# Attention and FFN in one kernel on eight cores: the order of the weight casts, of the work behind the attention, and of the FFN pieces inside it

## The chip, the cores and the metric

The kernel runs on the eight cores of one Trainium2 chip. Every core computes its own 2048 of the 16384 tokens and runs the same program; nothing is exchanged. The metric is the device time of one execution, in microseconds, of the slowest core.

## The reference

```python
def attn(x, Wqkv, bqkv, Wout, bout):        # x: tokens x 2048 = tokens x 32 channels x 64
    qkv = einsum('nlck,cki->nlci', x.reshape(N, L, 32, 64), Wqkv) + bqkv
    q, k, v = split(qkv, 3)
    scores = einsum('nlcd,nled->nldce', q, k) / 64 ** 0.5
    attn = softmax(scores, axis=-1)          # over the 32 channels e, per token, d and c
    ctx = einsum('nldcm,nlcd->nldm', attn, v)
    return einsum('nlck,ko->nlco', ctx.transpose(0, 1, 3, 2), Wout) + bout

def ffn(x, w_gate, w_up, w_down):            # 2048 -> 8192 -> 2048
    return (silu(x @ w_gate.T) * (x @ w_up.T)) @ w_down.T

x = x + layernorm(attn(layernorm(x), ...))   # x: 4 x 4096 x 2048, float32
x = x + layernorm(ffn(layernorm(x), ...))
```

The attention mixes the 32 channels of one token with each other, element by element, so it is work for the vector engine; the FFN is three large matrix products.

## The kernel before

Each core has 16 chunks of T = 128 tokens. Four chunks make a window of W = 512 tokens. The attention goes by chunks, the FFN by windows. Features lie on the partitions, tokens along the free dimension. Compute is in bf16, sums are in float32.

`Plan` collects the instructions of five in-order queues (TensorE, VectorE, ScalarE, GpSimd, SyncE). A wait is attached to an instruction; whatever is queued behind it on that engine waits too. The order of the calls in Python is the order on each queue.

**The start.** GpSimd issues the loads of `wqkv` and `wout`, then `dma_xb(0)` and `dma_xb(1)`, the loads of the first two chunks of x (which cast from float32 to bf16). The FFN weights come as float32 and are cast by twelve DMAs from HBM to HBM, 2048 rows each, into `wgc`, `wuc` and `wdc`. They are on GpSimd's queue as well: `emit_cast` takes two from the list `CASTQ` at the top of every slot. A load of a later chunk, `dma_xb(c + 2)`, waits until `x2` of chunk c - 1 is written, since there are three buffers.

**The slots.** The loop from L593 runs c from -1 to 16. A slot c has these parts, in this order:

- `post_a` for chunk c - 1: the product of `ctx` with `Wout` and its move to `ao_sb`.
- the preparation of chunk c + 1: square, statistics by matmuls with ones, the scalar row (`ln_stats_math`), and its broadcast.
- the attention of chunk c, in steps j = 0 to 16. `emit_s(j)` multiplies q and k (L753, VectorE), `emit_exp(j)` is the exponential (L790, ScalarE), `emit_z` sums over e (L762 to L772, VectorE), `emit_rz` takes the reciprocal as ln and exp (L779, L782, ScalarE), and `emit_uP` multiplies by v and adds into `ctx_sb` (L316, L325, L334, VectorE). `es_sb` has two buffers, so S(j) runs beside exp of j - 1.
- at j = 3, behind z and rz, `post_b` for chunk c - 1: the layer norm of `ao_sb` and the residual sum `x2c_sb` (L680 to L686), the statistics of x2 (into `a2b2_w`), the write of `x2c_sb` to `x2h` in HBM (the spill, SyncE), after the fourth chunk of a window `emit_xn2prep`, and `dma_xb(c + 2)`.
- the normalisation (L822, L826) and QKV of chunk c + 1 (`qkv_chunk`).

**The FFN.** A window is cut in 114 atoms: 32 `gu` (gate and up for 128 hidden features: 16 matmuls of 128x512 into `gps`, 16 into `ups`, then three activations, L377 to L383, and two VectorE multiplies, L387 and L392), 16 `down` (32 matmuls into `dps`, moved by ScalarE at L431 in the first half and added by VectorE at L435 in the second), 32 `gu`, 16 `down`, `ln4`, `bc4`, and 16 `fin` (output rows). `gps`, `ups`, `dps` and each weight tile have two buffers; the weight loads are on SyncE. The atoms of window w run in the four slots of window w + 1, 29 to a slot, and those of the last window in slot 16, with no attention beside them. In slots 4 to 15 `pull(k)` emits the next k atoms: eight at j = 3, directly behind `post_b`, and two in each later step, between rz and `emit_uP`, and so ahead of exp(j).

**xn2prep.** It broadcasts the statistics row of the window (L549, L554), reads three of four chunks of x2 back from HBM into `xn2_sb`, 16 reads (L565) queued behind the spill but waiting only for the spill of the third chunk, copies the fourth chunk from `x2c_sb` (L575), and normalises with 32 VectorE operations (L582, L585). The first gate matmul of the window waits for the last of them.

Of the kernel before, what the change touches and what calls it, by code (L numbers as in the profile page):

```python
# [8 lines left out]
ALU = mybir.AluOpType  # L9
# [42 lines left out]
def build_program(max_slot=NC):  # L52
# [106 lines left out]
    _castd = {"g": (wgc, wgT), "u": (wuc, wuT), "d": (wdc, wdT)}  # L159

    def emit_cast(name_, s):
        dst_, src_ = _castd[name_]
        def fcache(g, dst_=dst_, src_=src_, s=s):
            return g.dma_start(out=dst_[s * 2048:(s + 1) * 2048, :],
                               in_=src_[s * 2048:(s + 1) * 2048, :])
# [379 lines left out]
    def emit_xn2prep(w):  # L545
# [15 lines left out]
        for k in range(NFT):  # L561
            def d_r(s, w=w, k=k):
                src = x2h.rearrange("(fp p) tok -> p fp tok", p=128)[
                    :, k:k + 1, w * W:w * W + 3 * T]
                return s.dma_start(  # L565
                    out=xn2_sb.ap()[:, k * W:k * W + 3 * T].unsqueeze(1),
                    in_=src)
# [4 lines left out]
        xcv = x2c_sb.ap().rearrange("p (f t) -> p f t", f=NFT)  # L572
        xnv = xn2_sb.ap().rearrange("p (f w) -> p f w", f=NFT)[
            :, :, 3 * T:4 * T]
        tcp = plan.op("V", lambda v, xnv=xnv, xcv=xcv: v.tensor_copy(  # L575
            out=xnv, in_=xcv),
            deps=dep("xn2_free") + [last[f"x2_{CPW * w + CPW - 1}"]], inc="V")
        last["x2c_free2"] = tcp
        tv = None
        for k in range(NFT):  # L580
            xn2r = xn2_sb.ap()[:, k * W:(k + 1) * W]
            tv = plan.op("V", lambda v, xn2r=xn2r: v.tensor_mul(  # L582
                out=xn2r, in0=xn2r, in1=a2bc_sb.ap()),
                deps=[trs[k], tcp, ab2bc], inc="V")
            tv = plan.op("V", lambda v, xn2r=xn2r: v.tensor_sub(  # L585
                out=xn2r, in0=xn2r, in1=b2bc_sb.ap()), deps=[tv], inc="V")
# [6 lines left out]
    for c in range(-1, min(max_slot, NC) + 1):  # L593
# [34 lines left out]
        def post_a():  # L628
            if 0 <= c - 1 < NC:
                cp = c - 1  # L630
                ctx_tok = last[f"ctx_{cp}"]
                te = None
                for grp in range(4):
                    b = next_mbank()
                    bank_dep = dep(f"pm{b}", "wout") + [ctx_tok]
                    tk = None
                    fst = True
                    for i in range(4):
                        mp = grp * 4 + i
                        for par in (0, 1):  # L640
                            m = 2 * mp + par
                            def fn(tn, m=m, i=i, b=b, par=par):
                                return tn.matmul(
                                    out=mps[b].ap()[64 * par:64 * par + 64,
                                                    i * T:(i + 1) * T],
                                    lhsT=wout_sb.ap()[:, 64 * par:64 * par + 64],
                                    rhs=ctx_sb.ap()[:, m * T:(m + 1) * T],
                                    start=True, stop=True,
                                    tile_position=(0, 64 * par),
                                    skip_group_check=True)  # L650
                            tk = plan.op("T", fn, deps=bank_dep if fst else (),
                                         inc="T" if (i == 3 and par == 1) else None)
                            fst = False
                    def fe(a, grp=grp, b=b):
                        return a.activation(
                            out=ao_sb.ap()[:, grp * 4 * T:(grp + 1) * 4 * T],
                            in_=mps[b].ap()[:, 0:4 * T], func=AF.Identity,
                            bias=bo_sb.ap()[:, 0:1])
                    d = [tk] + (dep("ao_free") if grp == 0 else [])
                    te = plan.op("A", fe, deps=d, inc="A")  # L660
                    last[f"pm{b}"] = te
                last["ao"] = te
                last[f"ctxdone_{cp}"] = te

        def post_b():
            if 0 <= c - 1 < NC:
                cp = c - 1
                tsq = plan.op("A", lambda a: a.activation(  # L668
                    out=sq_sb.ap(), in_=ao_sb.ap(), func=AF.Square),
                    deps=[last["ao"]] + dep("sq_free"), inc="A")  # L670
                b3, tm3 = ln_stats_mms(ao_sb, last["ao"], tsq)
                t3 = ln_stats_math(b3, tm3)
                tbc3 = ln_bcast(t3, ab3_sb, "ab3free")
                a3 = ab3_sb.ap()[:, 0:T].unsqueeze(1).broadcast_to([128, NFT, T])
                b3r = ab3_sb.ap()[:, T:2 * T].unsqueeze(1).broadcast_to([128, NFT, T])
                ao3 = ao_sb.ap().rearrange("p (f t) -> p f t", f=NFT)
                sq3 = sq_sb.ap().rearrange("p (f t) -> p f t", f=NFT)
                x23 = x2c_sb.ap().rearrange("p (f t) -> p f t", f=NFT)
                xb3 = xb_sb[cp % 3].ap().rearrange("p (f t) -> p f t", f=NFT)
                tv = plan.op("V", lambda v, sq3=sq3, ao3=ao3, a3=a3: v.tensor_tensor(  # L680
                    out=sq3, in0=ao3, in1=a3, op=ALU.mult),
                    deps=[tbc3, tm3], inc="V")
                tv = plan.op("V", lambda v, sq3=sq3, b3r=b3r: v.tensor_tensor(
                    out=sq3, in0=sq3, in1=b3r, op=ALU.subtract), deps=[tv],
                    inc="V")
                tv = plan.op("V", lambda v, x23=x23, xb3=xb3, sq3=sq3: v.tensor_tensor(  # L686
                    out=x23, in0=xb3, in1=sq3, op=ALU.add),
                    deps=[tv] + dep("x2c_free", "x2c_free2")
                    + [last[f"xb{cp}"]], inc="V")
                last["ao_free"] = tv  # L690
                last["ab3free"] = tv
                last[f"x2_{cp}"] = tv
                tsq = plan.op("A", lambda a: a.activation(
                    out=sq_sb.ap(), in_=x2c_sb.ap(), func=AF.Square),
                    deps=[tv], inc="A")
                b2, tm2 = ln_stats_mms(x2c_sb, tv, tsq)
                last["sq_free"] = tm2
                t2 = ln_stats_math(b2, tm2)
                cl2 = cp % CPW
                tcp = plan.op("V", lambda v, cl2=cl2: v.tensor_copy(  # L700
                    out=a2b2_w.ap()[0:1, cl2 * T:(cl2 + 1) * T],
                    in_=ab_row.ap()[0:1, 0:T]), deps=[t2] + dep("a2b2free"),
                    inc="V")
                tcp = plan.op("V", lambda v, cl2=cl2: v.tensor_copy(
                    out=a2b2_w.ap()[0:1, W + cl2 * T:W + (cl2 + 1) * T],
                    in_=ab_row.ap()[0:1, T:2 * T]), deps=[tcp], inc="V")
                last["abrow_free"] = tcp
                if cl2 == CPW - 1:
                    last[f"a2b2_{cp // CPW}"] = tcp
                def d_s(s, cp=cp):  # L710
                    dst = x2h.rearrange("(fp p) tok -> p fp tok", p=128)[
                        :, :, cp * T:(cp + 1) * T]
                    return s.dma_start(out=dst, in_=x2c_sb.ap().rearrange(
                        "p (f t) -> p f t", f=NFT))
                ts = plan.op("S", d_s, deps=[tv], inc="Dxw")
                last["x2c_free"] = ts
                last[f"spill_c{cp}"] = ts
                if cp % CPW == CPW - 1:
                    last[f"spill_w{cp // CPW}"] = ts
# [4 lines left out]
            if 2 <= c + 2 < NC:  # L724
                dma_xb(c + 2)
# [257 lines left out]
```

How the kernel before makes its waits and increments, by code:

```python
    def run_stream(eng_handle, name):  # L847
        hw = {k: 0 for k in sems}
        for fn, waits, inc in plan.ops[name]:
            for s, v in waits:
                if v > hw[s]:
                    eng_handle.wait_ge(sems[s], v)
                    hw[s] = v
            inst = fn(eng_handle)
            if inc is not None:
                inst.then_inc(sems[inc], 16 if inc.startswith("D") else 1)
        for s in qsems.get(name, ()):
            v = plan.counts.get(s, 0)
            if v > hw.get(s, 0):
                eng_handle.wait_ge(sems[s], v)
                hw[s] = v
        return hw
# [18 lines left out]
        @block.sync  # L881
        def _(sync):
            hw = run_stream(sync, "S")
            if out_final and hw.get("Do", 0) < out_final:
                sync.wait_ge(sems["Do"], out_final)
```

## Time and profile before

| | us |
|---|---|
| median of two runs | 6245.49 |
| the two runs | 6144.6 and 6346.37 |
| the profiled execution | 6144.14 |
| its span, slowest core | 6142.2 |
| its span, fastest core | 6116.6 |

All times below are from the profiled execution, on its slowest core, counted from the start of the span. How its parts are read: the page gives busy time over the whole span, which is a mean over stages that have different limits. The windows give the same for a stretch. The timeline gives instructions in order of time, merged where an engine repeats the same one without a gap; a bracket names the idle time before the first of them and what ended it. The work around the attention is best read from the starts of S (L753), one in each step.

### The profile page before, as it was taken

To read this page: it belongs to the slowest core of one execution; us is meant where nothing else is said; L and a number is where in the kernel's file an instruction comes from. 1 tells how busy PE (TensorE), PEld (TensorE's weight loads), DVE (VectorE), ACT (ScalarE), POOL (GpSimd) and SP (SyncE) were. 2 spreads that over 40 slices of the span, in tenths; PEclk is the share of its full clock that TensorE was granted. 3 is DMA by queue.
4 is the path that set the end of the run, shared out by engine and by line. 5 is a ranking of instruction groups with operands and counts; after the bars stand their busy time and mean duration, and the time that the engine had idled before them with its cause. 6 is when DMAs were issued, how large, how long until landed. Compare 5 with 4: busy or idle time off the path is not lost.

```text
span 6142.2 us, 47439 instructions; the slowest of 8 cores (6116.6 to 6142.2 us)
## 1 busy us (share of the span) xinstructions
PE 3165.0 (52%) x15285; PEld 1482.0 (24%) x15536; DVE 3236.0 (53%) x3684; ACT 2053.4 (33%) x2953; POOL 16.5 (0%) x34
## 2 busy tenths in 40 slices
PE   1001011583939550483857750186675842299993
PEld 0000010232414220232323320132333320144441
DVE  5556667574555637466464736656464745610112
ACT  3324244243343412344243322334243432221210
POOL 0000000000000000000000000000000000000000
PEclk9965555796969775696978875597887966599996
DMA  9999958331414121230413221141332311244442
GB/s 114 108 111 112 110 59 89 109 108 45 146 34 134 54 70 40 65 131 26 146 55 116 90 70 34 27 135 62 103 103 79 117 52 45 65 152 136 158 139 80
DMA packets 177940, 556.82 MB, mean 91 GB/s; under 512 B 49568, under 2 KB 65952, under 8 KB 174496
## 3 DMA queue, kind: packets, MB, share of 16 engines
q1 hardware_dynamic: 171840, 442.60, 22.2%
q0 software_dynamic: 5856, 111.18, 16.2%
q8 instruction: 127, 2.08, 0.1%
q14 instruction: 117, 0.96, 0.1%
HBM read 639.73 MB, written 125.83 MB: 125 GB/s over the span
## 4 chain that ended last, share of the span: by engine, by line
DVE 34%; PE 28%; issue 14%; ACT 13%; DMA 8%; another core or an unknown queue 2%; DVEq 1%; SPq 0%; ACTq 0%; POOL 0%; POOLq 0%
PE dps L419 11%; DVE es_sb L325 9%; PE gps L357 8%; PE ups L367 7%; DVE ctx_sb L334 7%; DVE zs_sb L768 5%; DVE zs_sb L762 5%; DMA wd_sb<-wdc 4%; ACT kd_sb L266 2%; DMA x2s_sb<-x2h 2%; ACT m_sb L383 1%; ACT e_sb L380 1%; ACT e_sb L377 1%; ACT v_sb L303 1%
## 5 line engine op out<-in xcount | busy, mean ns | idle before, releaser
L357 PE MATMUL gps<-xn_sb,wg_sb 128*128 128x512 bf16 x4008 | 968.9, 394 | 259.0 <-DVE gated_sb L392 150.0
L419 PE MATMUL dps<-gated_sb,wd_sb 128*128 128x512 bf16 x4013 | 911.4, 381 | 90.9 <-DMA wd_sb<-wdc 64.7
L790 ACT ACTIVATE es_sb<-es_sb 128x4096 bf16<-128x4096 bf16 x256 | 922.1, 3602 | 19.6 <-DVE es_sb L753 19.6
L367 PE MATMUL ups<-xn_sb,wu_sb 128*128 128x512 bf16 x4016 | 920.3, 379 | 4.2
L779 ACT ACTIVATE rz_sb<-zf_sb 128x128 bf16<-128x128 bf16 x256 | 79.2, 309 | 2156.2 <-DVE zf_sb L772 2156.2
L253 PE MATMUL mps<-xn_sb,wqkv_sb 128*128 128x128 bf16 x512 | 72.4, 302 | 1407.9 <-DVE xn_sb L826 1356.7
L387 DVE TENSOR_TENSOR t_sb<-m_sb,gps 128x512 bf16<-128x512 bf16 x256 | 176.2, 688 | 1035.6 <-ACT m_sb L383 1029.5
L753 DVE TENSOR_TENSOR es_sb<-q_sb,kd_sb 128x4096 bf16<-128x4096 bf16 x256 | 585.0, 2290 | 37.6 <-ACT q_sb L303 13.6
L325 DVE TENSOR_TENSOR es_sb<-es_sb,u_sb 128x4096 bf16<-128x4096 bf16 x256 | 586.9, 2292 | 28.3 <-DVE u_sb L316 2.3
L357 PEld LDWEIGHTS gps<-xn_sb,wg_sb 128*128 128x128 bf16 x4096 | 408.4, 101 | 790.8 <-issue 354.7
L334 DVE TENSOR_TENSOR ctx_sb<-ctx_sb,es_sb 128x4096 bf16<-128x4096 bf16 x240 | 550.1, 2292 | 25.3 <-DVE es_sb L325 0.5
L419 PEld LDWEIGHTS dps<-gated_sb,wd_sb 128*128 128x128 bf16 x4096 | 389.6, 98 | 612.0 <-issue 181.7
L367 PEld LDWEIGHTS ups<-xn_sb,wu_sb 128*128 128x128 bf16 x4096 | 400.8, 98 | 483.3
L762 DVE TENSOR_TENSOR zs_sb<-es_sb 128x2048 bf16<-128x2048 bf16 x256 | 312.2, 1220 | 183.8 <-ACT es_sb L790 183.8
L768 DVE TENSOR_TENSOR zs_sb<-zs_sb 128x1024 bf16<-128x1024 bf16 (+2 forms) x768 | 360.9, 470 | 82.0 <-DVE zs_sb L768 2.8
L253 PEld LDWEIGHTS mps<-xn_sb,wqkv_sb 128*128 128x128 bf16 x512 | 45.8, 129 | 1437.9 <-issue 1437.9
L377 ACT ACTIVATE e_sb<-gps 128x512 f32<-128x512 f32 x256 | 151.6, 592 | 693.2 <-PE gps L357 683.8
L193 PE MATMUL mps<-sq_sb,ones_c 128*1 128x128 bf16 x768 | 85.8, 301 | 489.8 <-ACT sq_sb L668 474.2
L206 DVE TENSOR_SCALAR st_sb<-mps 1x128 f32<-1x128 f32 x48 | 13.4, 279 | 605.3 <-PE mps L193 605.3
L392 DVE TENSOR_TENSOR gated_sb<-t_sb,ups 128x512 bf16<-128x512 bf16 x256 | 176.2, 688 | 84.8 <-PE ups L367 71.1
L435 DVE TENSOR_TENSOR y_sb<-y_sb,dps 128x512 bf16<-128x512 bf16 x64 | 43.9, 686 | 319.3 <-PE dps L419 319.3
L193 PEld LDWEIGHTS mps<-sq_sb,ones_c 128*1 128x1 bf16 x768 | 73.9, 118 | 501.9 <-issue 501.9
(85 smaller groups left out, 1884.0 us busy)
## 6 DMA issues: line engine op xcount, KB each, us to landing
wg_sb<-wgc SPq DMA_DIRECT2D x256, 512.0 KB, 3.6
wu_sb<-wuc SPq DMA_DIRECT2D x256, 512.0 KB, 3.7
wd_sb<-wdc SPq DMA_DIRECT2D x256, 512.0 KB, 3.4
wgc<-wgH POOLq DMA_DIRECT2D x4, 8192.0 KB, 218.9
wuc<-wuH POOLq DMA_DIRECT2D x4, 8192.0 KB, 294.5
wdc<-wdH POOLq DMA_DIRECT2D x4, 8192.0 KB, 122.8
yT<-outs_sb SPq DMA_DIRECT2D x64, 256.0 KB, 2.9
xb_sb<-xH POOLq DMA_DIRECT2D x16, 512.0 KB, 9.5
```

What stands on the lines that cost most here:

```text
L325: tp = plan.op("V", lambda v, s3=s3, ub=ub: v.tensor_tensor(out=s3, in0=s3, in1=ub, op=ALU.mult), deps=[tu], inc="V")
L334: tg = plan.op(eng, lambda g, buf=buf: g.tensor_add(out=ctx_sb.ap(), in0=ctx_sb.ap(), in1=buf.ap()), deps=[tp, last[f"ctxadd_{c}_{j - 1}"] ...
L357: return tn.matmul(out=gps[pb].ap(), lhsT=wg_sb[pb].ap()[:, ft * 128:(ft + 1) * 128], rhs=xn2_sb.ap()[:, ft * W:(ft + 1) * W], start=(ft = ...
L367: return tn.matmul(out=ups[pb].ap(), lhsT=wu_sb[pb].ap()[:, ft * 128:(ft + 1) * 128], rhs=xn2_sb.ap()[:, ft * W:(ft + 1) * W], start=(ft = ...
L377: ta = plan.op("A", lambda a, pb=pb: a.activation(out=e1_sb.ap(), in_=gps[pb].ap(), func=AF.Exp, scale=-1.0), deps=[tgate] + dep("e1free") ...
L387: tv = plan.op("V", lambda v, pb=pb: v.tensor_mul(out=t1_sb[pb].ap(), in0=m_sb[pb].ap(), in1=gps[pb].ap()), deps=[ta, tgate] + dep(f"t1fre ...
L392: tv = plan.op("V", lambda v, hs=hs, pb=pb: v.tensor_mul(out=gated_sb.ap()[:, hs * W:(hs + 1) * W], in0=t1_sb[pb].ap(), in1=ups[pb].ap()), ...
L419: return tn.matmul(out=dps[pb].ap(), lhsT=wd_sb[wb].ap()[:, sh * 128:(sh + 1) * 128], rhs=gated_sb.ap()[:, ht * W:(ht + 1) * W], start=(ht ...
L753: v.tensor_tensor(out=s3, in0=qb, in1=k3, op=ALU.mult), deps=d, inc="V")
L762: tz = plan.op("V", lambda v, buf=buf: v.tensor_add(out=zs_sb.ap(), in0=buf.ap()[:, 0:16 * T], in1=buf.ap()[:, 16 * T:32 * T]), deps=[last ...
L768: tz = plan.op("V", lambda v, ww=ww: v.tensor_add(out=zs_sb.ap()[:, 0:ww], in0=zs_sb.ap()[:, 0:ww], in1=zs_sb.ap()[:, ww:2 * ww]), deps=[t ...
L790: ta = plan.op("A", lambda a, buf=buf: a.activation(out=buf.ap(), in_=buf.ap(), func=AF.Exp, scale=0.125), deps=[last[f"s_{c}_{j}"]], inc="A")
```

## The change

The change has four parts.

1. All twelve casts are emitted ahead of `dma_xb(0)` and `dma_xb(1)`, in the order gate, up, down for each quarter. Before, two were emitted at the top of each slot, behind the loads of x.
2. `post_a` and `post_b` with `xn2prep` and `dma_xb(c + 2)` both stand at the top of the slot, ahead of the preparation of chunk c + 1. Before, `post_b` stood at j = 3.
3. The atoms are pulled one by one: one between `emit_uP(j - 1)` and `emit_exp(j)`, and one behind `emit_exp(j)`, from step 0 on.
4. `xn2prep` reads all four chunks from HBM, after the last spill of the window has landed; the copy from `x2c_sb` goes.

The body of `post_a` and `post_b` is the same but for its place. The diff, cut to its core:

```diff
-    _castd = {"g": (wgc, wgT), "u": (wuc, wuT), "d": (wdc, wdT)}
-
-    def emit_cast(name_, s):
-        dst_, src_ = _castd[name_]
-        def fcache(g, dst_=dst_, src_=src_, s=s):
...
-        last[f"wc{name_}{s}"] = plan.op("G", fcache, inc=f"Dwc{name_}{s}")
-
-    CASTQ = [("g", 0), ("u", 0), ("g", 1), ("u", 1), ("g", 2), ("u", 2),
-             ("g", 3), ("u", 3), ("d", 0), ("d", 1), ("d", 2), ("d", 3)]
+    for s in range(4):
+        for name_, dst_, src_ in (("g", wgc, wgT), ("u", wuc, wuT),
+                                  ("d", wdc, wdT)):
+            def fcache(g, dst_=dst_, src_=src_, s=s):
+                return g.dma_start(out=dst_[s * 2048:(s + 1) * 2048, :],
+                                   in_=src_[s * 2048:(s + 1) * 2048, :])
+            last[f"wc{name_}{s}"] = plan.op("G", fcache, inc=f"Dwc{name_}{s}")
...
                 src = x2h.rearrange("(fp p) tok -> p fp tok", p=128)[
-                    :, k:k + 1, w * W:w * W + 3 * T]
+                    :, k:k + 1, w * W:(w + 1) * W]
...
-            d = dep("xn2_free") + [last[f"spill_c{CPW * w + CPW - 2}"]]
+            d = dep("xn2_free") + [last[f"spill_w{w}"]]
...
-        tcp = plan.op("V", lambda v, xnv=xnv, xcv=xcv: v.tensor_copy(
-            out=xnv, in_=xcv),
-            deps=dep("xn2_free") + [last[f"x2_{CPW * w + CPW - 1}"]], inc="V")
-        last["x2c_free2"] = tcp
...
-        for _ in range(2):
-            if CASTQ:
-                emit_cast(*CASTQ.pop(0))
-
-        if 0 <= c < NC:
-            post_a()
...
-        def post_a():
-            if 0 <= c - 1 < NC:
...
-        def post_b():
-            if 0 <= c - 1 < NC:
...
+        if 0 <= c - 1 < NC:
+            cp = c - 1
+            ctx_tok = last[f"ctx_{cp}"]
...
+        if 0 <= c - 1 < NC and (c - 1) % CPW == CPW - 1:
+            emit_xn2prep((c - 1) // CPW)
+
+        if 2 <= c + 2 < NC:
+            dma_xb(c + 2)
...
                 if j >= 1:
                     emit_z(j - 1)
                     emit_rz(j - 1)
-                if j == 3:
-                    post_b()
-                if j >= 3:
-                    pull(8 if j == 3 else 2)
                 if j >= 1:
                     emit_uP(c, j - 1)
+                pull(1)
                 if j < NJ:
                     emit_exp(j)
-        else:
-            post_a()
-            post_b()
+                pull(1)
```

## Rows read from the trace of the kernel before

**Rows 1.** the page, its first row: the span of the slowest core

```profile
span 6142.2 us, 47439 instructions; the slowest of 8 cores (6116.6 to 6142.2 us)
```

**Rows 2.** stage windows: us, busy us by engine (count), granted clock, DMA share, GB/s

```profile
1830.00:2179.00 349.00, 230.81 (x1103) 107.87 (x1120) 201.65 (x223) 133.14 (x194) 0.47 (x1) 0.82 0.28 91
...
5330.00:6142.00 812.00, 680.87 (x3046) 300.16 (x3108) 141.54 (x237) 142.21 (x232) 0.00 (x0) 0.93 0.40 134
```

**Rows 3.** timeline of GpSimd: start us, us, engine, line, operation, destination<-source, count

```profile
5.94 0.60 POOL L175 DMA_DIRECT2D xb_sb<-xH  x1
```

**Rows 4.** the tile xb_sb: issue to landing, us, over its 16 loads

```profile
DMA to landing us min/median/max: 7.4/9.5/333.7
```

**Rows 5.** a window while casts run, columns as in rows 2

```profile
24.50:340.00 315.50, 29.33 (x229) 19.82 (x230) 164.74 (x162) 109.20 (x190) 0.00 (x0) 1.00 1.00 110
```

**Rows 6.** the chain that ended last: start us, us, what

```profile
2.72 21.77 DMA xb_sb<-xH
...
268.51 71.16 another core or an unknown queue
```

**Rows 7.** VectorE's waits: who waited for what, us, times, longest us

```profile
DVE x2c_sb L686 <- DMA x2h<-x2c_sb: 30.1, 1, 30.1
```

**Rows 8.** timeline of VectorE in attention slots, and the last slot's last product

```profile
840.39 4.47 DVE L753 TENSOR_TENSOR es_sb<-q_sb,kd_sb 128x4096 bf16<-128x4096 bf16 x2
...
896.35 2.29 DVE L753 TENSOR_TENSOR es_sb<-q_sb,kd_sb 128x4096 bf16<-128x4096 bf16 x1
...
907.86 2.29 DVE L753 TENSOR_TENSOR es_sb<-q_sb,kd_sb 128x4096 bf16<-128x4096 bf16 x1
...
1043.37 1.22 DVE L822 TENSOR_TENSOR xn_sb<-xb_sb,ab_sb 128x2048 bf16<-128x2048 bf16 x1
...
1073.09 4.47 DVE L753 TENSOR_TENSOR es_sb<-q_sb,kd_sb 128x4096 bf16<-128x4096 bf16 x2
...
5306.93 2.29 DVE L334 TENSOR_TENSOR ctx_sb<-ctx_sb,es_sb 128x4096 bf16<-128x4096 bf16 x1
```

**Rows 9.** timeline of a mixed slot: S(3), first gate, S(4), one step, S(5)

```profile
1811.66 2.29 DVE L753 TENSOR_TENSOR es_sb<-q_sb,kd_sb 128x4096 bf16<-128x4096 bf16 x1
...
1842.38 5.14 PE L357 MATMUL gps<-xn_sb,wg_sb 128*128 128x512 bf16 x15 [8.96 <-DMA wg_sb<-wgc]
...
1905.21 2.29 DVE L753 TENSOR_TENSOR es_sb<-q_sb,kd_sb 128x4096 bf16<-128x4096 bf16 x1
...
1913.58 0.60 ACT L377 ACTIVATE e_sb<-gps 128x512 f32<-128x512 f32 x1
...
1915.79 0.69 DVE L387 TENSOR_TENSOR t_sb<-m_sb,gps 128x512 bf16<-128x512 bf16 x1 [0.70 <-ACT m_sb L383]
...
1922.30 2.29 DVE L753 TENSOR_TENSOR es_sb<-q_sb,kd_sb 128x4096 bf16<-128x4096 bf16 x1
```

**Rows 10.** timeline of TensorE in down atoms

```profile
1528.15 24.75 PE L419 MATMUL dps<-gated_sb,wd_sb 128*128 128x512 bf16 x110 [0.32 <-DMA wd_sb<-wdc]
```

**Rows 11.** timeline of post_b in a mixed slot, its first and its last operation

```profile
1473.53 1.89 ACT L668 ACTIVATE sq_sb<-ao_sb 128x2048 bf16<-128x2048 bf16 x1
...
1492.15 0.18 DVE L704 COPY a2b_w<-ab_row 1x128 bf16<-1x128 bf16 x1
```

**Rows 12.** timeline of xn2prep on VectorE, first multiply and last subtraction

```profile
1127.13 0.43 DVE L582 TENSOR_TENSOR xn_sb<-xn_sb,a2bc_sb 128x512 bf16<-128x512 bf16 x1 [2.62 <-DMA xn_sb<-x2h]
...
1140.77 0.43 DVE L585 TENSOR_TENSOR xn_sb<-xn_sb,b2bc_sb 128x512 bf16<-128x512 bf16 x1
```

**Rows 13.** DMA issues by line: count, KB each, median us to landing

```profile
x2h<-x2c_sb SPq DMA_DIRECT2D x16, 512.0 KB, 4.4
...
xn_sb<-x2h SPq DMA_DIRECT2D x64, 96.0 KB, 2.6
```

**Rows 14.** two windows of mixed steps, columns as in rows 2

```profile
1932.00:1949.00 17.00, 16.64 (x63) 6.81 (x64) 12.46 (x14) 7.67 (x9) 0.00 (x0) 0.82 0.33 106
...
2717.00:2734.00 17.00, 13.47 (x62) 6.00 (x62) 12.45 (x14) 7.72 (x9) 0.00 (x0) 1.00 0.37 120
```

More of the change, by code:

```diff
@@ L563, in d_r @@
                 src = x2h.rearrange("(fp p) tok -> p fp tok", p=128)[
-                    :, k:k + 1, w * W:w * W + 3 * T]
+                    :, k:k + 1, w * W:(w + 1) * W]
                 return s.dma_start(
-                    out=xn2_sb.ap()[:, k * W:k * W + 3 * T].unsqueeze(1),
+                    out=xn2_sb.ap()[:, k * W:(k + 1) * W].unsqueeze(1),
                     in_=src)
-            d = dep("xn2_free") + [last[f"spill_c{CPW * w + CPW - 2}"]]
+            d = dep("xn2_free") + [last[f"spill_w{w}"]]
             if k >= 4:
@@ L583, in emit_xn2prep @@
                 out=xn2r, in0=xn2r, in1=a2bc_sb.ap()),
-                deps=[trs[k], tcp, ab2bc], inc="V")
+                deps=[trs[k], ab2bc], inc="V")
             tv = plan.op("V", lambda v, xn2r=xn2r: v.tensor_sub(
@@ L626, in pull @@
                     emit_fin(a[1], a[2])
-        def post_a():
-            if 0 <= c - 1 < NC:
[L630 to L663, printed above, removed]
@@ L665, in post_b @@
-        def post_b():
-            if 0 <= c - 1 < NC:
[L667 to L719, printed above, removed]
-            if 0 <= c - 1 < NC and (c - 1) % CPW == CPW - 1:
-                emit_xn2prep((c - 1) // CPW)
-            if 2 <= c + 2 < NC:
-                dma_xb(c + 2)
@@ new lines, in build_program, with fn, fe, d_s @@
+        if 0 <= c - 1 < NC:
+            cp = c - 1
+            ctx_tok = last[f"ctx_{cp}"]
+            te = None
+            for grp in range(4):
+                b = next_mbank()
+                bank_dep = dep(f"pm{b}", "wout") + [ctx_tok]
+                tk = None
+                fst = True
+                for i in range(4):
+                    mp = grp * 4 + i
+                    for par in (0, 1):
+                        m = 2 * mp + par
+                        def fn(tn, m=m, i=i, b=b, par=par):
+                            return tn.matmul(
+                                out=mps[b].ap()[64 * par:64 * par + 64,
+                                                i * T:(i + 1) * T],
+                                lhsT=wout_sb.ap()[:, 64 * par:64 * par + 64],
+                                rhs=ctx_sb.ap()[:, m * T:(m + 1) * T],
+                                start=True, stop=True,
+                                tile_position=(0, 64 * par),
+                                skip_group_check=True)
+                        tk = plan.op("T", fn, deps=bank_dep if fst else (),
+                                     inc="T" if (i == 3 and par == 1) else None)
+                        fst = False
+                def fe(a, grp=grp, b=b):
+                    return a.activation(
+                        out=ao_sb.ap()[:, grp * 4 * T:(grp + 1) * 4 * T],
+                        in_=mps[b].ap()[:, 0:4 * T], func=AF.Identity,
+                        bias=bo_sb.ap()[:, 0:1])
+                d = [tk] + (dep("ao_free") if grp == 0 else [])
+                te = plan.op("A", fe, deps=d, inc="A")
+                last[f"pm{b}"] = te
+            last["ao"] = te
+            last[f"ctxdone_{cp}"] = te
+            tsq = plan.op("A", lambda a: a.activation(
+                out=sq_sb.ap(), in_=ao_sb.ap(), func=AF.Square),
+                deps=[last["ao"]] + dep("sq_free"), inc="A")
+            b3, tm3 = ln_stats_mms(ao_sb, last["ao"], tsq)
+            t3 = ln_stats_math(b3, tm3)
+            tbc3 = ln_bcast(t3, ab3_sb, "ab3free")
+            a3 = ab3_sb.ap()[:, 0:T].unsqueeze(1).broadcast_to([128, NFT, T])
+            b3r = ab3_sb.ap()[:, T:2 * T].unsqueeze(1).broadcast_to([128, NFT, T])
+            ao3 = ao_sb.ap().rearrange("p (f t) -> p f t", f=NFT)
+            sq3 = sq_sb.ap().rearrange("p (f t) -> p f t", f=NFT)
+            x23 = x2c_sb.ap().rearrange("p (f t) -> p f t", f=NFT)
+            xb3 = xb_sb[cp % 3].ap().rearrange("p (f t) -> p f t", f=NFT)
+            tv = plan.op("V", lambda v, sq3=sq3, ao3=ao3, a3=a3: v.tensor_tensor(
+                out=sq3, in0=ao3, in1=a3, op=ALU.mult),
+                deps=[tbc3, tm3], inc="V")
+            tv = plan.op("V", lambda v, sq3=sq3, b3r=b3r: v.tensor_tensor(
+                out=sq3, in0=sq3, in1=b3r, op=ALU.subtract), deps=[tv],
+                inc="V")
+            tv = plan.op("V", lambda v, x23=x23, xb3=xb3, sq3=sq3: v.tensor_tensor(
+                out=x23, in0=xb3, in1=sq3, op=ALU.add),
+                deps=[tv] + dep("x2c_free") + [last[f"xb{cp}"]], inc="V")
+            last["ao_free"] = tv
+            last["ab3free"] = tv
+            last[f"x2_{cp}"] = tv
+            tsq = plan.op("A", lambda a: a.activation(
+                out=sq_sb.ap(), in_=x2c_sb.ap(), func=AF.Square),
+                deps=[tv], inc="A")
+            b2, tm2 = ln_stats_mms(x2c_sb, tv, tsq)
+            last["sq_free"] = tm2
+            t2 = ln_stats_math(b2, tm2)
+            cl2 = cp % CPW
+            tcp = plan.op("V", lambda v, cl2=cl2: v.tensor_copy(
+                out=a2b2_w.ap()[0:1, cl2 * T:(cl2 + 1) * T],
+                in_=ab_row.ap()[0:1, 0:T]), deps=[t2] + dep("a2b2free"),
+                inc="V")
+            tcp = plan.op("V", lambda v, cl2=cl2: v.tensor_copy(
+                out=a2b2_w.ap()[0:1, W + cl2 * T:W + (cl2 + 1) * T],
+                in_=ab_row.ap()[0:1, T:2 * T]), deps=[tcp], inc="V")
+            last["abrow_free"] = tcp
+            if cl2 == CPW - 1:
+                last[f"a2b2_{cp // CPW}"] = tcp
+            def d_s(s, cp=cp):
+                dst = x2h.rearrange("(fp p) tok -> p fp tok", p=128)[
+                    :, :, cp * T:(cp + 1) * T]
+                return s.dma_start(out=dst, in_=x2c_sb.ap().rearrange(
+                    "p (f t) -> p f t", f=NFT))
+            ts = plan.op("S", d_s, deps=[tv], inc="Dxw")
+            last["x2c_free"] = ts
+            if cp % CPW == CPW - 1:
+                last[f"spill_w{cp // CPW}"] = ts
```

5 lines of the change are left out of this document (removed).

## The prediction

> **What bounds the kernel now.** I read four views. The page's span [rows 1] and the stage windows come first: in a slot that mixes attention and FFN, TensorE is busy 231 of 349 us and VectorE 202, so neither bounds it alone and they are used by turns; the last 812 us are FFN alone, with TensorE at 84% [rows 2]. Second, GpSimd's queue and the landing of what it issues: x0 and x1 go out before the casts of the weights, x2 behind four casts, at 5.94 us [rows 3], and it took 333.7 us to land where the median is 9.5 us [rows 4]. Third, VectorE's timeline, where one step of attention (S, z, u, product, ctx) takes 11.51 us with no gap to speak of, and a slot of attention alone 232.7 us [rows 8]. Fourth, the same timeline in a mixed slot, where step 3 holds a block of eight FFN atoms and the later steps two each [rows 9]. So attention slots are bound by VectorE, blocks of atoms by TensorE, and mixed steps by the loop VectorE - ScalarE - VectorE.
>
> **The start.** Before, x0 has landed at 24.5 us (2.72 + 21.77 [rows 6]). After, twelve casts stand ahead of it in the same queue. Cost of one: x2, issued at 5.94, landed at 339.6; x0 and x1 with wqkv had landed by 24.5, so four casts took 315 us, 78.8 us each [rows 3, 4, 6]. The other bound: the queue moves 110 GB/s with its engines fully busy [rows 5], and a cast of 8192 KB (8.39 MB) at that rate is 76.3 us. Twelve are 915 to 945 us; I take 78 us, 936 us. All of it is exposed: the first statistics, the first QKV and everything behind them wait for x0. No other work exists.
> Two waits go in return. The slot that needs x2 stood 71.2 us until it landed [rows 6], and the write of x2c once waited 30.1 us for its spill, which shared the engines with casts [rows 7]. After the change no cast is left in flight by then. Net start: +936 - 71 - 30 = +835 us. Casting earlier helps nothing: FFN begins after S(0) of slot 4 at 1073 us [rows 8], which is later than 12 x 78 us, and among VectorE's and TensorE's waits none names a cast.
>
> **post_b goes to the top of the slot.** Its chain (square, statistics, broadcast, x2c, square, statistics, copies) runs from 1473.53 to 1492.33, 18.8 us, with VectorE mostly idle, at step 3 [rows 11]. At the top it is just as exposed, because S(0) is queued behind it on VectorE. ScalarE is free for the next chunk's square a little before that chain ends (three small VectorE operations end it), so about 1 us a slot is saved: -15 us for 15 slots. The spill and its queued weight loads on SyncE move with it. Today the weight loads stand behind the spill and the first gate matmul waits 8.96 us for them, in the block [rows 9], within the 63 us below; after, they land under the chain and the next chunk's statistics. That gain is in the next part's first step.
>
> **xn2prep.** Reads now wait for the last spill to land: 4.4 us, then 2.6 us for a read [rows 13], about 7.8 us after x2c is written with two issues. The second half of post_b's chain, some 9 of its 18.8 us, and the broadcasts lie between x2c and the first multiply in any case, so the first read is in time; later reads come four at a time about every 3 us, while VectorE needs 3.4 us for four rows. Today that first multiply itself waited 2.62 us for its read [rows 12], beside casts. The copy of the last quarter (0.7 us) goes. Bounds 0 to +6 us for each of 4 windows; I take +1 each. Three windows let the next chunk's statistics start under VectorE's 14 us of multiplies, -5 us each. Together -11 us.
>
> **The atoms.** Before: step 3 takes eight. S(3) starts at 1811.66 and S(4) at 1905.21 [rows 9]: 93.6 us, less the step's own 11.5 and post_b's 18.8, leaves 63.2 us for eight atoms with attention standing still. The later 10.5 steps take two each; 1905.21 to 1922.30 is 17.1 us, 5.6 over the plain step: 58.5 us. Sum 122 us for 29 atoms. Check: S(0) of slot 4 at 1073.09 to the end of slot 15 at 5309.2 is 4236 us. Plain, this is 11 slots of 232.7, 203 for the last (840.39 to 1043.37 [rows 8]), 13 less for a slot end without preparation of the next chunk, and three xn2preps of 17.3 (from 2.62 and a copy of 0.67 before 1127.13 to 1141.2 [rows 12]): 2802 us. The atoms therefore add 1434 us, 119.5 a slot, 478 a window.
> After, one atom stands before exp(j) and one behind it, in steps 0 to 14. VectorE's order in a step is S, z, u, product, ctx (11.5 us), then the pairs of multiplies of A and of B. ScalarE, after rz, does A's three, exp (3.6 us), and B's three. From the start of B's first activation to B's first multiply is 2.2 us (1913.58 to 1915.79 [rows 9]). rz is done 6.3 us into the step, A's three end at 8.4, exp at 12.0, B's multiply starts at 14.2, and its two end at 15.8 us. The step is 15.8 us, 4.3 over plain, against 17.1 before: exp now hides under u, product and ctx with A, and only B sticks out. TensorE needs 7.2 us for an atom's 32 matmuls (110 in 24.75 us [rows 10]), 14.4 to 14.8 for a pair; so it stays under the gate pairs and just sets the pace of the down pairs: +3.3 us, as VectorE has almost nothing to do there.
> Step 0 must start cold: gate at the lower clock about 5.4 us as at 1842.38 (15 in 5.14 us [rows 9]), then a pair of atoms, S(1) 17.5 us after S(0) against 2.4: +15. A gate slot: 15 + 13 x 4.3 + 1.6 = 72.5 us for 29 atoms. That saves 47 of 119.5. The slots with downs in them save about 43 each (down pairs are a little cheaper in both orders, and a change of kind costs a late weight load). The slot with ln4 and the outputs keeps those as they are, with the same neighbours on VectorE, and saves on its first eight downs: 63 us less 15 + 3 x 3.3 and some loss at ln4, 33. Sum of a window 166; three windows -498 us. The fourth window stands alone at the end in both [rows 2] and doesn't change.
>
> **Sum.** 6142 span (6144.1 for the execution, which is the lower of the two runs shown, 6144.6; the median, 6245.5, lies 101 above) + 835 - 15 - 11 - 498 = 6455 against 6144. I say 6450 us.
>
> **Where the terms may fail.** The start is bounded within 30 us. The atoms' term is the soft one. From below: nothing given back. From above: TensorE's and ScalarE's part hides wholly, and only the 2.8 us of VectorE in a gate pair (4 x 0.69) stays, 1.5 us less in 12 x 13 steps: 234 us, 6220.
>
> **The clock.** Mixed steps hold the granted clock at 1.00, the level of 2.4 GHz, with TensorE busy 13.5 of 17 us; in another it was 0.82, and the same work took 16.6 us [rows 14]. By these rows the new step, at most 14.4 of 15.8 us busy, mostly keeps the upper level, and a dip costs a microsecond or so. A rule speaks against it: the Trainium skill, "TensorE: Matmul & The Clock Gate", The HAM clock gate, says that the half rate is the default state and only activity releases it, so a loop with regular gaps may fall back. What it would cost is the third rival.
>
> **Rivals.**
> First, the start costs as said and the slots give nothing back: the new step is no shorter than the old (dips of the clock, weights late behind one another), and what the block loses is lost in steps 0 to 3 as well. 6144 + 835 - 26 = 6950 us. For it: TensorE has up to 91% of each step to fill, with one pair of buffers. Against: the same loop at 79% shows idle TensorE between pairs. 0.09; halfway cases (6650 to 6900) 0.08.
> Second, the other side: x0 does not stand behind the casts, because the queue serves them together or faster. The point from which it decides: the rest of the sum is -625 us (-71 - 30 - 26 - 498), so it would be even at a delay of 625 us, that is a rate of 161 GB/s instead of 110. With no delay at all it is 5520 us. Against: the row of 333.7 us shows the order, and the engines were full. 0.03.
> Third, the clock falls to 1.2 GHz in mixed steps. A pair then takes about 29 us (twice 14.4), 13 us more in some 13 steps of 12 slots: about +2000, 8450 us. 0.03. The rule named above would make it so; the row of 1.00 speaks against.
> Fourth, more is given back than forecast, up to the bound of 6220: 0.05.
> Main case: my forecast, 6450, with its own range 6340 to 6600: 0.72.
>
> **How the numbers follow.** The range takes my forecast's own range and as much of the halfway cases and the larger gain as leaves 2 in 10 out: 6310 to 6680. The chances count 2%, about what a measurement of this kernel can tell from no change. 2% above 6144 is 6267. Faster by over 2% only with the second rival, and a little of the unknown: 0.04. Within 2%: the far end of the fourth: 0.05. Slower: 0.91.
>
> **What would show it.** x0 lands at 940 to 975 us and all engines are idle until then; S(0) to S(0) in attention slots stays 231 to 233 us, with no wait of 71; S to S in gate steps is near 15.8 us; mixed slots last about 300 to 320 us instead of about 350 [rows 2]; the last stage stays 812 us. Wrong if x0 lands before 650 us, or if mixed steps exceed 17 us, or if a mixed step's granted clock falls to 0.50.

## The result and the profile after

| | us |
|---|---|
| executions compared, changed kernel | 6414 to 6432 (5 runs) |
| executions compared, kernel before | 6140 to 6151 (4 runs) |
| ratio of these | 1.042, 95% interval 1.036 to 1.048 |
| profiled execution, changed kernel | 6431.6, span 6430.0 |
| median of all runs, changed kernel | 6572.9 (11 runs) |

The median stands 141 us above the profiled execution because in seven of its eleven runs the cores of a die got a lower clock and took longer; everything below compares executions, or the cores of a die, without that. The forecast was 6450, the profiled execution took 6431.6.

The page of the changed kernel begins with the span and, in 40 slices of 161 us, the busy tenths of each engine and the clock.

```profile
span 6430.0 us, 47520 instructions; the slowest of 8 cores (6397.8 to 6430.0 us)
...
PE   0000000110119696961396968606877865099993
...
DVE  0000007668667655756585657475856665720112
...
PEclk9999999755559787975697979757978877599996
DMA  9999980000014232421242423213333322144442
```

The lines for the other engines are left out. For six slices only the DMA engines work. Then four slots of attention alone run with the DMA engines nearly idle. The row on the loads of x, from the view of that tile, and the row of who waited for them:

```profile
  DMA xb_sb<-xH: 944.8, 1
...
DMA to landing us min/median/max: 8.7/10.2/940.0
```

The longest landing is 940.0 us, where it was 333.7 us before [rows 4]. Stage windows of the changed kernel (us; busy us of TensorE, its weight loads, VectorE, ScalarE, GpSimd, with counts; then granted clock, DMA share, GB/s): the start, one mixed slot with the same atoms as the one in [rows 2], and the last stage.

```profile
24.00:944.00 920.00, 0.00 (x0) 0.00 (x0) 0.00 (x0) 0.00 (x0) 0.00 (x0) 1.00 1.00 109
2491.00:2787.00 296.00, 229.81 (x1122) 106.98 (x1122) 200.05 (x224) 132.03 (x193) 0.53 (x1) 0.87 0.35 107
5618.00:6430.00 812.00, 685.86 (x3108) 300.56 (x3108) 140.73 (x236) 142.29 (x232) 0.00 (x0) 0.92 0.41 135
```

The mixed slot holds the same work, 230 us of TensorE and 200 us of VectorE, in 296 us where it was 349. In windows of 812 us at the end of both kernels TensorE is busy for about the same time, 686 and 681 us. The borders of the stages, from VectorE's timeline: the first operation of the first QKV input, the end of slot 3, and the last product of slot 15.

```profile
953.65 1.22 DVE L792 TENSOR_TENSOR xn_sb<-xb_sb,ab_sb 128x2048 bf16<-128x2048 bf16 x1 [1.17 <-ACT ab_sb L232]
...
1861.45 1.22 DVE L792 TENSOR_TENSOR xn_sb<-xb_sb,ab_sb 128x2048 bf16<-128x2048 bf16 x1
...
5594.79 2.29 DVE L330 TENSOR_TENSOR ctx_sb<-ctx_sb,es_sb 128x4096 bf16<-128x4096 bf16 x1
```

Against the kernel before, read at the same borders (its spans by [rows 1] and [rows 8], its first QKV input at 33.6 us), this gives the whole difference in us:

| stretch | before | after | difference |
|---|---|---|---|
| start to the first QKV input | 33.6 | 953.7 | +920 |
| slots 0 to 3 | 1009.8 | 907.8 | -102 |
| slots 4 to 15 | 4265.9 | 3735.6 | -530 |
| last window | 832.9 | 832.9 | 0 |

### The profile page after: what moved, and what is told of

It reads as the page before. It is cut to its first block, busy times and chain, and to the rows that moved or that the text cites. A ratio compares the mean times of both kernels' runs of the same rounds, so it can differ in the third digit from the quotient of the medians.

```text
span 6430.0 us, 47520 instructions; the slowest of 8 cores (6397.8 to 6430.0 us)
## 1 busy us (share of the span) xinstructions
PE 3181.9 (49%) x15536; PEld 1480.1 (23%) x15536; DVE 3219.5 (50%) x3680; ACT 2043.2 (32%) x2953; POOL 16.4 (0%) x34
## 4 chain that ended last, share of the span: by engine, by line
PE 29%; DVE 27%; another core or an unknown queue 15%; issue 11%; ACT 11%; DMA 6%; DVEq 1%; SPq 0%; ACTq 0%
PE dps L415 11%; PE gps L353 9%; PE ups L363 7%; DVE es_sb L321 6%; DVE zs_sb L743 4%; DVE es_sb L728 4%; DMA wd_sb<-wdc 3%; DVE zs_sb L737 3%; DVE ctx_sb L330 3%; ACT kd_sb L262 2%; DMA x2s_sb<-x2h 2%; PE mps L189 1%; ACT v_sb L299 1%; ACT q_sb L299 1%
## 5 line engine op out<-in xcount | busy, mean ns | idle before, releaser
L353 PE MATMUL gps<-xn_sb,wg_sb 128*128 128x512 bf16 x4096 | 951.2, 386 | 100.7 <-DVE gated_sb L388 85.4
L415 PE MATMUL dps<-gated_sb,wd_sb 128*128 128x512 bf16 x4096 | 946.6, 391 | 77.0 <-DMA wd_sb<-wdc 43.1
L181 PE MATMUL mps<-xb_sb,ones_c 128*1 128x128 bf16 x256 | 25.5, 277 | 946.9 <-DMA xb_sb<-xH 944.8
L181 PEld LDWEIGHTS mps<-xb_sb,ones_c 128*1 128x1 bf16 x256 | 22.7, 110 | 949.7 <-issue 949.7
```

The costliest lines, as they stand in the source:

```text
L353: return tn.matmul(out=gps[pb].ap(), lhsT=wg_sb[pb].ap()[:, ft * 128:(ft + 1) * 128], rhs=xn2_sb.ap()[:, ft * W:(ft + 1) * W], start=(ft = ...
L415: return tn.matmul(out=dps[pb].ap(), lhsT=wd_sb[wb].ap()[:, sh * 128:(sh + 1) * 128], rhs=gated_sb.ap()[:, ht * W:(ht + 1) * W], start=(ht ...
```

## The experiments

Each kernel is the one named, with the edit shown, cut to its core. Edits leave the computed values as they are. A time is that of one execution where no second is given. The runs come from several chips, and these differ: the kernel before took 6140 to 6151 us on the first, 6116 to 6132 in most of its executions beside the casts-by-slot, casts-first, block and pairs kernels, 6137 beside the held block, and 6148 to 6157 beside the kernels with six casts ahead, with three loads first and with casts tied to spills. So between groups a difference of 20 to 30 us can't be told from one between chips.

### The casts alone, taken out and put in

Two kernels take the start apart from the rest. The first, from the changed kernel:

```diff
-    (all twelve casts ahead of dma_xb(0))
+        for _ in range(2):            # top of each slot c, from -1
+            if CASTQ:
+                emit_cast(*CASTQ.pop(0))
```

> The changed kernel with one part undone: the casts are again two a slot behind the loads of x. Theory (the start delay is the place of x0 in the queue, 920 us, less 102 us of waits that come back with casts under the first slots): 6431 - 920 + 102 = 5613 us, x0 lands near 24 us, mixed slots stay 296 to 335 us. Rival (part of the mixed slots' gain exists because all casts were done before): mixed slots go back towards 345 us and the time is 5700 to 6100 us. Rival (the delay is bandwidth and not order): x0 still lands hundreds of us late.

Measured: 5613.5 us (5615.1 in a second execution), against the 5613 expected. Mixed slots lasted 296 to 337 us. So the gain in the mixed slots doesn't need the casts to be done before. That the time agrees to 1 us is luck: the waits in the first slots came back as 133 us and not 102, and slots 4 to 15 took 3708.0 us against 3735.6, of which some 20 us are a lower clock in one slot of the changed kernel's profiled execution (see below, "The clock"). The second, from the kernel before, has only all casts ahead of x0.

> The kernel before with nothing changed but the casts, all twelve ahead of x0. Theory: 6144 + 920 - 102 = 6962 us, x0 lands near 944 us, no wait for x2 and none for the spill. If the parts of the change don't add up, the time lies more than 60 us from it.

Measured: 6946.4 us, 16 from the expected 6962; the longest landing of x was 931.3 us. The two halves of the change add up, within what the chips differ by.

### Half of the casts ahead

```diff
+    for _ in range(6):
+        emit_cast(*CASTQ.pop(0))
     dma_xb(0)
     dma_xb(1)
+    dma_xb(2)
+    while CASTQ:
+        emit_cast(*CASTQ.pop(0))
...
-        if 2 <= c + 2 < NC:
+        if 3 <= c + 2 < NC:
             dma_xb(c + 2)
```

> The changed kernel with six casts ahead of the loads of x0, x1 and x2, and six behind them: half the dose. Theory (the delay is linear in the casts ahead, 77 us each): x0 lands near 484 us, 460 earlier; the first spill, issued near 700 us, stands beside the other casts until they end near 955 us, so the next write of x2c waits some 30 us: 6431 - 460 + 30 = about 6000 us. Rival (the delay has a fixed part, such as one long setup of the queue): x0 lands well off 484 us.

Measured: 5957.6 us. The view of the tile of x gives the landing:

```profile
DMA to landing us min/median/max: 7.5/9.4/485.9
```

With 12, 6 and 0 casts ahead, the first load is there after 944.8, 485.7 and 24 us: 77 us for each of the first six casts, 76.5 for each of the second six. The delay is linear, and no fixed part shows. The wait of 30 us for a spill did not come: that spill was issued at 741 us and took 220 us to land, less than a slot. This is 30 of the 42 us under the expectation; the mixed slots were 19 us shorter as well (3716.8 against 3735.6), which again is about the slot with the lower clock.

### The atoms, in three steps

These keep the changed kernel's start, and place the atoms in other ways. First, the old placing:

```diff
                     emit_rz(j - 1)
+                if j >= 3:
+                    pull(8 if j == 3 else 2)
                 if j >= 1:
                     emit_uP(c, j - 1)
-                pull(1)
                 if j < NJ:
                     emit_exp(j)
-                pull(1)
```

> The changed kernel (post_b at the top, casts first) with the old placing of the atoms: eight at step 3, two in each later step, between rz and u. Theory (the mixed slots' gain of 530 us comes from the atoms' placing): 6431 + 400 to 500 = 6830 to 6930 us, up to 9 us a slot less than the full gain back, since the weights now land ahead of the block. Rival (the gain comes from post_b's move, which lets weights land early and the statistics run without a stall): under 6520 us.

Measured: 6768.7 us, and 6771.4 on another chip. That is 337 us over the changed kernel: neither the 400 to 500 of the theory nor the rival's under 90. Against the kernel with only the casts moved it is 178 us less. So 170 to 180 us of the gain in the mixed slots come with `post_b`'s move, while the atoms stand in the block. Second, pairs from step 0 on, both ahead of exp:

```diff
+                pull(2)
                 if j >= 1:
                     emit_uP(c, j - 1)
-                pull(1)
                 if j < NJ:
                     emit_exp(j)
-                pull(1)
```

> The changed kernel with the atoms spread from step 0, two a step, but both between rz and u, ahead of exp, as the old pairs stood. It separates the block from the place of exp. Theory (both count): a gate step takes 17.1 us instead of 15.2, about 1.9 us in 96 steps of two gate atoms and less in the others: 6431 + 180 to 230 = 6610 to 6660 us. Rival (the block alone made the loss, since its 63 us leave attention standing): 6430 to 6460 us. Rival (the place of exp alone): 6830 us or more.

Measured: 6579.9 us, 148 over the changed kernel and 189 under the block. Both the block and the place of exp count. The place of exp came out under the 180 to 230 us expected, in part because the changed kernel's profiled execution holds the slot with the lower clock. The borders of slots 4 to 15 on VectorE's timeline, in the kernel with only the casts moved, the one with the block, and this one, in this order:

```profile
1854.05 1.22 DVE L814 TENSOR_TENSOR xn_sb<-xb_sb,ab_sb 128x2048 bf16<-128x2048 bf16 x1
...
6109.36 2.29 DVE L330 TENSOR_TENSOR ctx_sb<-ctx_sb,es_sb 128x4096 bf16<-128x4096 bf16 x1
```

```profile
1847.89 1.22 DVE L792 TENSOR_TENSOR xn_sb<-xb_sb,ab_sb 128x2048 bf16<-128x2048 bf16 x1
...
5933.14 2.29 DVE L330 TENSOR_TENSOR ctx_sb<-ctx_sb,es_sb 128x4096 bf16<-128x4096 bf16 x1
```

```profile
1854.32 1.22 DVE L791 TENSOR_TENSOR xn_sb<-xb_sb,ab_sb 128x2048 bf16<-128x2048 bf16 x1
...
5740.10 2.29 DVE L330 TENSOR_TENSOR ctx_sb<-ctx_sb,es_sb 128x4096 bf16<-128x4096 bf16 x1
```

The twelve slots take 4257.6, 4087.5 and 3888.1 us, and 3735.6 in the changed kernel. So in this order of steps moving `post_b` (with `xn2prep` and its edit) brought 170 us, breaking up the block 199, and putting exp between the atoms 152, or about 170 without the lower clock in one slot. Another order, with the atoms spread while `post_b` stays at step 3, was not run; it might divide the 522 us in another way.

### What moving post_b brings

The prediction took `post_b` to be just as exposed at the top. On VectorE it is: slots 0 to 3, which have no atoms, took 909.4 us with the casts alone moved, and 907.0 with `post_b` moved too, under 1 us a slot less. TensorE's timeline of the block kernel shows the rest, in a slot whose S(0) starts at 2580.54 and S(3) at 2606.38:

```profile
2581.06 6.00 PE L353 MATMUL gps<-xn_sb,wg_sb 128*128 128x512 bf16 x16
...
2586.89 3.62 PE L363 MATMUL ups<-xn_sb,wu_sb 128*128 128x512 bf16 x16
2590.35 3.62 PE L353 MATMUL gps<-xn_sb,wg_sb 128*128 128x512 bf16 x16
2593.80 3.62 PE L363 MATMUL ups<-xn_sb,wu_sb 128*128 128x512 bf16 x16
...
2616.67 5.26 PE L353 MATMUL gps<-xn_sb,wg_sb 128*128 128x512 bf16 x16 [19.25 <-DVE gated_sb L388]
```

Two whole atoms run during steps 0 to 2, as far as the two buffers reach, and then TensorE waits 19 us for VectorE to free one. With `post_b` at step 3, its statistics matmuls and its spill stood ahead of these atoms in the queues of TensorE and SyncE. To price that, the last kernel of this group holds the slot's first atom back until S(3) is done (gate and down atoms alike; the diff shows the gate's wait, on top of the block of eight):

```diff
+                if j == 3:
+                    last["hold"] = last[f"s_{c}_3"]
                 if j >= 3:
                     pull(8 if j == 3 else 2)
...
-        first = [tg, last[f"xn2_{w}"]] + dep(f"gufree{pb}")
+        first = [tg, last[f"xn2_{w}"]] + dep(f"gufree{pb}", "hold")
```

> As e3_block_of_eight, but TensorE may start the slot's first atom only when S(3) is done, so that it can't run two atoms ahead during steps 0 to 2 as e3's trace shows it does. Weights still land early. Theory (moving post_b to the top paid 15 us a slot because its matmuls and its spill no longer stand ahead of the first atoms: about half by TensorE running ahead and half by the weights): S(3) to S(4) grows from 59.7 to about 67 us, 12 slots, 6769 + 90 = 6860 us, between e3 and e2 (6946). Rival (running ahead brings nothing, since VectorE and ScalarE take the atoms up one by one anyway): 6769 us, within 20.

Measured: 6866.4 us against 6771.4 for the block kernel beside it, 95 us or 7.9 a slot. Its timeline:

```profile
2622.42 2.29 DVE L728 TENSOR_TENSOR es_sb<-q_sb,kd_sb 128x4096 bf16<-128x4096 bf16 x1
2625.24 5.18 PE L353 MATMUL gps<-xn_sb,wg_sb 128*128 128x512 bf16 x15 [28.06 <-DVE es_sb L728]
```

The first gate matmul now stands behind S(3), after 28 us of idle TensorE, in every one of the twelve slots. So 95 us of the 170 are TensorE running ahead (105 by slots 4 to 15 alone, 4188.7 against 4083.4). For the remaining 65 to 75 us the kernel with only the casts moved has a candidate in the same slot, the wait for weights behind `post_b`'s spill:

```profile
2648.81 6.49 PE L353 MATMUL gps<-xn_sb,wg_sb 128*128 128x512 bf16 x16 [5.18 <-DMA wg_sb<-wgc]
```

In nine of its twelve mixed slots the first atom waits so for weights, 2.5 to 7.3 us, 46 us in all; in the other three it waits for `xn2prep`. In the held kernel no first atom waits for weights. So these 46 us fit the larger part of the rest; no run isolates them, and 20 to 30 us stay open.

### The waits in the first slots, and a kernel that beats both

With the casts by slot, 133 us of waits stand in slots 1 and 2 of the first kernel above: 49 for x2 and 84 for a spill. The next kernel is that one, with x2 loaded ahead of the casts too:

```diff
     dma_xb(0)
     dma_xb(1)
+    dma_xb(2)
```

> The kernel e1_casts_by_slot with x2 loaded ahead of the casts as well. Theory (a spill issued while casts are outstanding lands only when they have drained, near 640 us): the wait of 49 us for x2 goes, but the next write of x2c is reached that much earlier and waits that much longer for the spill; 5600 to 5625 us, no gain. Rival (the two waits are independent, and the spill takes a fixed time): 5613 - 49 = 5564 us.

Cores 4 to 7 of its profiled execution took 5621 to 5639 us (all eight 5593 to 5612 before the edit, on a chip on which the kernel before is about 25 us faster), so no gain. VectorE's wait on such a core:

```profile
DVE x2c_sb L672 <- DMA x2h<-x2c_sb: 143.7, 1, 143.7
```

The 49 us for x2 are gone, and the wait for the spill grew from 84 to 144 us. The spill beside outstanding casts lands when they have drained (see the last section). So the casts were tied to the spills, with x2 still loaded first:

```diff
+        if c == -1:
+            for _ in range(3):
+                emit_cast(*CASTQ.pop(0))
...
             dma_xb(c + 2)
+        if c >= 1:
+            for i in range(3):
+                if CASTQ:
+                    emit_cast(*CASTQ.pop(0), deps=[last["x2c_free"]])
```

> As e6_three_x_first, but three casts at the start and three more behind the landing of each of the first three spills, so that no spill has casts ahead of it. Theory: both waits of the first slots go, 5613 - 49 - 84 = 5480 us, up to 20 more where the last casts run into the first FFN slot. Rival (the loads of x still stand behind three casts of 230 us and are late): 5550 to 5700 us.

Measured: 5514 to 5530 us, ratio to the kernel before 0.895 (0.890 to 0.900). The numbers are five executions and the ratio's 95% interval. GpSimd's timeline shows the order working: the three casts of a slot go out when the spill has landed, for which GpSimd waits 4.64 us here.

```profile
280.81 0.56 POOL L176 DMA_DIRECT2D xb_sb<-xH  x1 [274.81 <-DVE x2c_sb L673]
286.01 0.56 POOL L164 DMA_DIRECT2D wuc<-wuH  x1 [4.64 <-DMA x2h<-x2c_sb]
```

It is 35 to 50 us over the expectation, of which up to 25 can be the chip. Three casts fill a slot almost exactly, so each later spill still meets the tail of the last ones: GpSimd waits 13.7 and 21.8 us for the next two. The last three casts run until the first window's `xn2prep`, which then waits for its reads:

```profile
DVE xn_sb L576 <- DMA xn_sb<-x2h: 26.9, 3, 23.4
```

That slot is 23 us longer than with the casts by slot. The last kernel has the old `xn2prep` on top of it (three of four chunks read, no wait for the last spill, a copy of the fourth).

> As e8_casts_behind_spills, but with the old xn2prep (three of four chunks read, without waiting for the last spill, and a copy of the fourth from x2c_sb). It measures the last part of the change. Theory of the prediction: the same within 10 us of e8 (the first read is in time in either form, each of four windows 0 to 6 us apart). Rival (the reads that wait for the spill hold up the normalisation and the weights queued behind them): 20 to 60 us faster than e8.

Measured: 5518 us, ratio 0.895 (0.891 to 0.899), the same within 10 us. Here the first multiply waits 19.5 us for its read instead of 23.4. So the last part of the change is worth less than 10 us either way, and no run tells it from nothing.

## Why the prediction was right, point by point

The sum of 6455 us counts from 6144 us; from the 6142 with which it opens it would be 6453. This changes nothing.

**The start.** Predicted 936 us, measured 920. x0 landed at 944.8 instead of 24.5 us, 76.7 us a cast. Of the two bounds the rate of the queue, 110 GB/s in [rows 5], was the close one (76.3 us). The 78.8 us from x2's landing had other traffic in it. In the kernel before, from 24.5 to 340 us, the queue of the casts moved 34.64 MB (packets, MB, share of the 16 engines), and four casts are 33.55:

```profile
q0 software_dynamic: 1276, 34.64, 100.3%
```

Half a dose gave half the delay.

**The waits that go.** Predicted -101 us, measured -102 over slots 0 to 3. No wait for x2 or for a spill is left there.

**The mixed slots.** Predicted -524 us for all three parts in them (-15, -11, -498), measured -530, or about -550 without the slot with the lower clock. The sum was right and the split was not. Moving `post_b` was put at -15, with the early weights counted among the atoms' gain ("That gain is in the next part's first step") and TensorE's running ahead of S(3) not named at all; taken by itself it brought 170 with the block still in place. The atoms were put at -498, reckoned from the kernel before, and brought 352 from there. So the two terms overlap: the -498 was measured against a block that `post_b`'s move had already made cheaper. By kind of slot the sum holds: the first to fourth slot of a window became 57, 39, 49 and 32 us shorter (mean of three windows), where the terms give about 52, 44, 44 and 34; the 39 would be about 45 without the lower clock.

**The step.** Predicted 15.8 us, measured 15.2. From the changed kernel's timeline of one step:

```profile
2018.82 2.28 DVE L728 TENSOR_TENSOR es_sb<-q_sb,kd_sb 128x4096 bf16<-128x4096 bf16 x1
...
2025.00 0.58 ACT L373 ACTIVATE e_sb<-gps 128x512 f32<-128x512 f32 x1
...
2026.93 3.60 ACT L765 ACTIVATE es_sb<-es_sb 128x4096 bf16<-128x4096 bf16 x1
...
2030.44 0.58 ACT L373 ACTIVATE e_sb<-gps 128x512 f32<-128x512 f32 x1
...
2032.63 0.69 DVE L383 TENSOR_TENSOR t_sb<-m_sb,gps 128x512 bf16<-128x512 bf16 x1 [1.03 <-ACT m_sb L379]
2033.42 0.69 DVE L388 TENSOR_TENSOR gated_sb<-t_sb,ups 128x512 bf16<-128x512 bf16 x1
2034.03 2.28 DVE L728 TENSOR_TENSOR es_sb<-q_sb,kd_sb 128x4096 bf16<-128x4096 bf16 x1
```

The order is as worked out: A's activations, exp, B's, and VectorE idles only 1.03 us before B's first multiply. The sum had spaced the activations by about 0.4 us too much: B's begin 11.6 us into the step and not 12.0, and VectorE's operations follow each other a little faster. Steps with a down pair took 14 to 16 us where the clock was 1.00, as in the sum. Some kinds of step passed the 17 us that the prediction named as a sign of being wrong, and none speaks against the mechanism: step 0 (16 to 18 us, as in the sum), the step with the change from down to gate atoms (25 to 29 us, 22.0 before), the step with `ln4` (44 to 45 us in both kernels), and steps with output rows (16.5 to 18.5 us, 15.8 to 17.7 before), a loss of under 1 us each that the sum left out. The last kind is the down steps of one slot at a lower clock, below.

**The clock.** In the gate steps it held. Two windows of such steps:

```profile
2004.00:2021.00 17.00, 15.77 (x74) 6.96 (x73) 14.22 (x14) 7.62 (x9) 0.00 (x0) 1.00 0.43 125
2021.00:2038.00 17.00, 15.76 (x74) 6.96 (x72) 14.13 (x16) 7.62 (x9) 0.00 (x0) 1.00 0.49 139
```

TensorE is busy 15.8 of 17 us and the granted clock is 1.00, its level of 2.4 GHz. The gaps left, 1.2 us, didn't bring the lower level. So the third rival, a fall to 1.2 GHz in these steps, did not come about. In stretches without a matmul the granted clock differs and costs nothing: it reads 1.00 from 24 to 944 us, and 0.50 from 3000 to 3100, in steps with output rows (0.50 in such steps of the kernel before too). The Trainium skill, "TensorE: Matmul & The Clock Gate", The HAM clock gate, says that the throttled state is the default and activity lifts it; the steps with output rows agree, the start does not, and the gate steps, with TensorE busy 93% of the time, don't test it.

Elsewhere the clock did cost time. In the second mixed slot of the profiled execution, with down pairs, cores 0 to 3 had a granted clock of 0.81, between the two levels, and cores 4 to 7 had 1.00. The same window on core 1 (the slowest core) and on core 4:

```profile
2292.00:2352.00 60.00, 59.27 (x227) 24.51 (x227) 36.80 (x31) 16.73 (x18) 0.00 (x0) 0.81 0.37 123
...
2292.00:2352.00 60.00, 56.51 (x253) 24.17 (x257) 40.11 (x37) 21.00 (x20) 0.00 (x0) 1.00 0.43 141
```

TensorE is busy without a pause on core 1 and does 227 matmuls where core 4 does 253. From S(0) to S(0) the slot took 317 to 320 us on cores 0 to 3 and 297 to 300 on cores 4 to 7; in the kernel with the casts by slot it took 295 to 297 on all eight. So about 20 us of the 6431.6 are this, and a dip in the clock cost more than the "microsecond or so" of the prediction, since a down pair fills its step. What lowered the clock no run shows.

**xn2prep.** Predicted as hidden within 0 to 6 us. In the changed kernel's first window the first multiply waited 3.90 us for its read (2.62 before [rows 12]); in the last window it waited for the broadcast. The pair of kernels that differ in this part alone agree within 10 us, and the -11 us of the sum are too small for any run to show.

```profile
1907.69 0.42 DVE L571 TENSOR_TENSOR xn_sb<-xn_sb,a2bc_sb 128x512 bf16<-128x512 bf16 x1 [3.90 <-DMA xn_sb<-x2h]
```

**The rivals.** The first (nothing given back, 6950 us) is where the casts alone lead, 6946. The second, x0 past the casts, is excluded by the 944.8 us.

## What to carry to other kernels

Here a queue was served in the order of its issues (944.8 us for the first load behind twelve casts, 485.7 behind six), so the first thing that the compute needs goes ahead of bulk work, and bulk work goes where nothing waits: that alone is 920 us, less some 100 of waits. When work moves between queues in order, ask for each engine what stood behind it: `post_b` cost VectorE the same at either place, but at the top it let TensorE run ahead, 95 of 170 us. A change that loses in one place may hold a gain in another; taking its parts one at a time gave a kernel that takes 10.5% less time than the one before the change.

## What the runs showed of the hardware that was not expected

A transfer on SyncE's queue beside outstanding casts on GpSimd's gets a very small share. In the kernel with the casts by slot, one spill of 512 KB took 363.3 us to land, where the median is 4 to 5 us; it had been issued at 279.6 and landed at 642.9, when the casts had drained. The counts of that stretch (280 to 645 us), packets and MB in all, then packets, MB and share of the 16 engines for the queue of the casts and that of SyncE:

```profile
DMA packets 3622, 40.44 MB, mean 111 GB/s; under 512 B 2176, under 2 KB 2176, under 8 KB 2432
...
q0 software_dynamic: 1552, 39.85, 97.7%
q1 hardware_dynamic: 2064, 0.52, 1.0%
```

By its pattern the spill is 2048 packets of 256 bytes; the casts are 1552 packets of 25.7 KB (39.85 MB by their count). In that stretch the bytes go 1 to 77. While both queues have work their packets go one for one, as the counts from 400 to 500 us show; only in the last 85 us, where the casts run out, does SyncE's queue move more of them (830 against 294).

```profile
q0 software_dynamic: 499, 11.11, 99.0%
q1 hardware_dynamic: 499, 0.13, 0.9%
```

The Trainium skill, "DMA: Bandwidth & Descriptors", Queues, rings and completion order, says that each engine goes round the queues that have work and drains a whole packet from one before it turns to the next; the counts agree, if the packets of the profile are the page's, which no run here shows. The forecast had read the one wait of 30.1 us [rows 7] as a price, when it was what was left of a landing time that follows the casts: it became 84, 144 or 0 us as the next write came earlier or later.
